# Early-fusion transformer block on one Trainium2 core: the latent's high half laid on both halves of the partitions, two up products per tile in place of three

## The edit

The down weights are given twice over, side by side (256x128 in place of 256x64), so that the down product leaves the latent on partitions 0 to 63 and again on 64 to 127. ScalarE writes the high half of all 128 partitions directly from the bank, and then the float32 latent of 64 partitions, in place of the latent first and its rounding from the first result. The up weights' high half stands on partitions 0 to 63 of `wu_c` and their low half on 64 to 127. One product of 128 rows is then high times high plus high times low. The second product has 66 rows: the latent's low half against the weights' high half, and two rows of ones against the two halves of the up bias. In the first stage there are more instructions to build these weights and two small transfers of the bias halves. The diff, cut; what is left out gives the tiles and semaphores of the new names, and doubles the loads of the down bias and of `wu`:

```diff
@@ -105,15 +105,16 @@
         inw_h, inw_l = halves("inw", [P, KC, 3 * D])
         outw_h, outw_l = halves("outw", [P, KC, D])
         wq_h, wq_l = halves("wq", [P, KC, D])
-        wd_h, wd_l = halves("wd", [P, KC, LAT])
-        wu_h, wu_l = halves("wu", [LAT + 1, 2 * D])
+        wd_h, wd_l = halves("wd", [P, KC, 2 * LAT])
+        wu_c = sb("wu_c", [P, 2 * D], F16)
+        wu_b = sb("wu_b", [LAT + 2, 2 * D], F16)
         wo_h, wo_l = halves("wo", [P, KC, D])
         wg_h, wg_l = halves("wg", [P, KC, E])
         we_h, we_l = halves("we", [P, KC, E, D])
         ls = sb("ls", [P, H])
         inv_ls = sb("inv_ls", [P, H])
         half_ls = sb("half_ls", [P, 2 * H])
-        bd_s = sb("bd_s", [LAT, 1])
+        bd_s = sb("bd_s", [P, 1])
         bv_h, bv_l = halves("bv", [P, KC, P])
         bvec = sb("bvec", [P, D])
         bo_s = sb("bo_s", [P, D])
...
@@ -132,8 +133,9 @@
         mv = sb("mv", [P, 2])
         kpad = sb("kpad", [P, H // 2, 4, HD])
         vaug = [sb(f"vaug{p}", [P, H, HD + 1]) for p in range(2)]
-        lat = sb("lat", [LAT + 1, P])
-        lat_h, lat_l = halves("lat", [LAT + 1, P])
+        lat = sb("lat", [LAT, P])
+        lat_h = sb("lat_h", [P, P], F16)
+        lat_l = sb("lat_l", [LAT + 2, P], F16)
         qraw = sb("qraw", [P, D])
         qpad = sb("qpad", [P, H, 32])
         v48 = [sb(f"v48_{p}", [P, 16, 48]) for p in range(2)]
...
@@ -286,7 +291,10 @@
                 sp.wait_ge(parts_ready, 3)
                 for k in range(3):
                     sp.dma_start(brow[k:k + 1, :], bias_p[k][:, :]).then_inc(brow_in, 16)
-                sp.wait_ge(brow_in, 16 * 3)
+                sp.wait_ge(bu_ready, 1)
+                sp.dma_start(wu_b[LAT:LAT + 1, :], bu_h[LAT:LAT + 1, :]).then_inc(brow_in, 16)
+                sp.dma_start(wu_b[LAT + 1:LAT + 2, :], bu_l[LAT:LAT + 1, :]).then_inc(brow_in, 16)
+                sp.wait_ge(brow_in, 16 * 5)
 
             @block.scalar
             def _(act):
...
@@ -327,7 +335,10 @@
                     for n in due.get(i, ()):
                         piece(n)
                     if i == WU_AT:
-                        nc.scalar.activation(wu_h[:, :], wu_s[:, :], ACT.Copy).then_inc(w_hi, 1)
+                        nc.scalar.activation(wu_c[0:LAT, :], wu_s[0:LAT, :], ACT.Copy)
+                        nc.scalar.activation(wu_b[0:LAT, :], wu_s[0:LAT, :], ACT.Copy)
+                        nc.scalar.activation(bu_h[LAT:LAT + 2, :], bu_s[LAT:LAT + 2, :], ACT.Copy)
+                        nc.scalar.activation(wu_t[LAT:P, :], wu_s[LAT:P, :], ACT.Copy).then_inc(w_hi, 1)
                 for i in range(IMG_TILES - XT, IMG_TILES):
                     keep(i)
 
...
@@ -450,7 +461,9 @@
                         piece(n)
                     if i == WU_AT:
                         dve.wait_ge(w_hi, 15)
-                        nc.vector.tensor_tensor(wu_l[:, :], wu_s[:, :], wu_h[:, :], ALU.subtract)
+                        nc.vector.tensor_tensor(wu_c[LAT:P, :], wu_s[LAT:P, :], wu_t[LAT:P, :], ALU.subtract)
+                        nc.vector.tensor_tensor(bu_l[LAT:LAT + 2, :], bu_s[LAT:LAT + 2, :], bu_h[LAT:LAT + 2, :],
+                                                ALU.subtract).then_inc(bu_ready, 1)
                 for i in range(IMG_TILES - XT, IMG_TILES):
                     take(i)
 
...
@@ -643,9 +656,8 @@
                 if real(i, 1):
                     pe.wait_ge(p_latl, i + 2)
                     wait(pe, f_kvt, i + 1)
-                    nc.tensor.matmul(b_kv[:, :], lat_h[:, :], wu_h[:, :], start=True, stop=False)
-                    nc.tensor.matmul(b_kv[:, :], lat_h[:, :], wu_l[:, :], start=False, stop=False)
-                    nc.tensor.matmul(b_kv[:, :], lat_l[:, :], wu_h[:, :], start=False, stop=True).then_inc(f_kv, 1)
+                    nc.tensor.matmul(b_kv[:, :], lat_h[:, :], wu_c[:, :], start=True, stop=False)
+                    nc.tensor.matmul(b_kv[:, :], lat_l[:, :], wu_b[:, :], start=False, stop=True).then_inc(f_kv, 1)
                 if real(i, 0):
                     settle(pe, c_in)
                     pe.wait_ge(f_prt, i + 1)
...
@@ -692,11 +704,10 @@
                 if real(i, 1):
                     act.wait_ge(f_down, i + 2)
                     wait(act, p_latl, i + 1)
-                    nc.scalar.activation(lat[0:LAT, :], b_down, ACT.Identity, bias=bd_s[:, :],
+                    wait(act, f_kv, i + 1)
+                    nc.scalar.activation(lat_h[:, :], b_down, ACT.Identity, bias=bd_s[:, :], scale=1.0 / WS)
+                    nc.scalar.activation(lat[:, :], b_down[0:LAT, :], ACT.Identity, bias=bd_s[0:LAT, :],
                                          scale=1.0 / WS).then_inc(f_lat, 1)
-                    act.wait_ge(f_lat, i + 2)
-                    wait(act, f_kv, i + 1)
-                    nc.scalar.activation(lat_h[:, :], lat[:, :], ACT.Copy).then_inc(f_lath, 1)
                 if real(i, -1):
                     act.wait_ge(f_x2, i)
                     wait(act, p_t2, i - 1)
...
@@ -837,9 +848,9 @@
                     nc.gpsimd.tensor_tensor(qpad[:, :, 0:HD], qraw[:, :].rearrange("p (h d) -> p h d", d=HD),
                                             bq_s[:, :].rearrange("p (h d) -> p h d", d=HD), ALU.add).then_inc(f_qpad, 1)
                 if real(i, 1):
-                    pool.wait_ge(f_lath, i + 2)
+                    pool.wait_ge(f_lat, i + 2)
                     wait(pool, f_kv, i + 1)
-                    nc.gpsimd.tensor_tensor(lat_l[:, :], lat[:, :], lat_h[:, :], ALU.subtract).then_inc(p_latl, 1)
+                    nc.gpsimd.tensor_tensor(lat_l[0:LAT, :], lat[:, :], lat_h[0:LAT, :], ALU.subtract).then_inc(p_latl, 1)
                 if real(i, -1):
                     pool.wait_ge(f_ss2, i)
                     nc.gpsimd.tensor_tensor(t2[:, :], ss2[:, :], rms_ws[:, :], ALU.add).then_inc(p_t2, 1)
...
@@ -1175,7 +1186,7 @@
         "head": columns(np.repeat(a["L0_attn_head_scale"].reshape(H), HD)),
         "out_w": a["L0_attn_out_w"].T,
         "g1": columns(a["L0_ffn_gamma1"]), "wq": a["L0_ffn_Wq"],
-        "wd": a["L0_ffn_Wdown"], "bd": a["L0_ffn_bdown"], "wu": a["L0_ffn_Wup"], "bu": a["L0_ffn_bup"],
+        "wd": np.concatenate([a["L0_ffn_Wdown"]] * 2, axis=1), "bd": a["L0_ffn_bdown"], "wu": a["L0_ffn_Wup"], "bu": a["L0_ffn_bup"],
         "wo": a["L0_ffn_Wo"], "g2": columns(a["L0_ffn_gamma2"]),
         "wg": a["L0_ffn_Wg"], "we": a["L0_ffn_We"],
         "ident_c": np.eye(P, dtype=np.float32),
```

More of the change, by code:

```diff
@@ L155, in build @@
         wq_s = sb1("wq_s", [P, KC, D])
-        wd_s = sb1("wd_s", [P, KC, LAT])
-        wu_s = sb1("wu_s", [LAT + 1, 2 * D])
+        wd_s = sb1("wd_s", [P, KC, 2 * LAT])
+        wu_s = sb1("wu_s", [P, 2 * D])
+        wu_t = sb1("wu_t", [P, 2 * D], F16)
+        bu_s = sb1("bu_s", [P, 2 * D])
+        bu_h, bu_l = halves1("bu", [P, 2 * D])
         wo_s = sb1("wo_s", [P, KC, D])
@@ L198, in build @@
         ls_min, bv_ready = sem("ls_min"), sem("bv_ready")
-        parts_ready, brow_in = sem("parts_ready"), sem("brow_in")
+        parts_ready, brow_in, bu_ready = sem("parts_ready"), sem("brow_in"), sem("bu_ready")
         consts_ready, link1, gains_ready, w_hi = sem("consts_ready"), sem("link1"), sem("gains_ready"), sem("w_hi")
@@ L230, in build @@
         pieces += [(wq_s, wq_h, wq_l, "g1", c, slice(0, D)) for c in range(KC)]
-        pieces += [(wd_s, wd_h, wd_l, "g1", c, slice(0, LAT)) for c in range(KC)]
+        pieces += [(wd_s, wd_h, wd_l, "g1", c, slice(0, 2 * LAT)) for c in range(KC)]
         pieces += [(wo_s, wo_h, wo_l, "one", c, slice(0, D)) for c in range(KC)]
@@ L273, in _ @@
                         load(wf_in, (wq_s[:, :, :], wq.rearrange("(c p) n -> p c n", p=P)),
-                             (wd_s[:, :, :], wd.rearrange("(c p) n -> p c n", p=P)), (wu_s[0:LAT, :], wu),
-                             (wu_s[LAT:LAT + 1, :], bu.unsqueeze(0)), (g1_s[:, :], g1), (g2_s[:, :], g2))
+                             (wd_s[:, :, :], wd.rearrange("(c p) n -> p c n", p=P)), (wu_s[0:LAT, :], wu), (wu_s[LAT:2 * LAT, :], wu),
+                             (bu_s[LAT:LAT + 2, :], bu.unsqueeze(0).to_broadcast([2, 2 * D])), (g1_s[:, :], g1), (g2_s[:, :], g2))
                     if i == 10:
                         load(wf_in, (wo_s[:, :, :], wo.rearrange("(c p) n -> p c n", p=P)),
-                             (wg_s[:, :, :], wg.rearrange("(c p) n -> p c n", p=P)), (bd_s[:, :], bd.unsqueeze(1)))
+                             (wg_s[:, :, :], wg.rearrange("(c p) n -> p c n", p=P)), (bd_s[0:LAT, :], bd.unsqueeze(1)), (bd_s[LAT:P, :], bd.unsqueeze(1)))
                     if i == 11:
@@ L311, in piece @@
                     if n == attn_pieces:
-                        act.wait_ge(wf_in, 16 * 9)
+                        act.wait_ge(wf_in, 16 * 11)
                         act.wait_ge(gains_ready, 2)
@@ L353, in _ @@
                 pool.wait_ge(consts_ready, 1)
-                nc.gpsimd.memset(lat[LAT:LAT + 1, :], 1.0).then_inc(consts_ready, 1)
```

(9 more changed lines are left out.)

## What the kernel has to compute

```python
h = einsum('bhid,oi,od->bho', x, weighted_sum, weight)       # image tokens
h = concatenate([h, txt], axis=1)
h = h + attn(layernorm(h))                                   # 16 heads of 16, over the batch axis
# then h = h + ffn(layernorm(h)):
hh = rmsnorm(x, gamma1)
q  = (hh @ Wq + bq).reshape(b, t, 16, 16)
kv = ((hh @ Wdown + bdown) @ Wup + bup).reshape(b, t, 16, 32)   # Wdown 256x64, Wup 64x512
k, v = split(kv, 2, axis=-1)
out = softmax(q k^T / 4) v            # per token, head against head
x  = x + (out @ Wo + bo)
h2 = rmsnorm(x, gamma2)
gate = softmax(h2 @ Wg + bg)
return x + einsum('btd,edf,bte->btf', h2, We, gate)          # 8 experts of 256x256
```

## Baseline

| | |
|---|---|
| median of three runs | 861.35 us |
| lowest, highest | 856.09, 862.39 us |
| the profiled execution's own time | 864.38 us |
| its span in the profile | 862.5 us |
| TensorE (PE) busy | 798.4 us, 93% of the span |
| VectorE (DVE) busy | 732.3 us, 85% |
| GpSimd (POOL) busy | 413.6 us, 48% |
| ScalarE (ACT) busy | 336.5 us, 39% |

### Profiler output for the unedited kernel

How to read it: one execution, slowest core, us unless ns; L and a number is a source line. 1 busy time by engine, 2 the same in 40 slices (tenths; PEclk the granted TensorE clock), 3 DMA queues, 4 the chain that set the end, 5 groups by cost and what they waited for, 6 DMA issues and landing times.

```text
span 862.5 us, 48730 instructions
## 1 busy us (share of the span) xinstructions
PE 798.4 (93%) x20385; PEld 523.0 (61%) x20385; DVE 732.3 (85%) x1701; ACT 336.5 (39%) x871; POOL 413.6 (48%) x1158
## 2 busy tenths in 40 slices
PE   4999879899999999877899999999999999999998
PEld 3888645666666666554556566656666666656664
DVE  5799467999999999964689999999999999999996
ACT  4577332444444444322333333333333333333331
POOL 1342155566666666672355445554455445544321
PEclk9999887999999999975699999999999999999999
DMA  9975000000000000000000000000000000000000
GB/s 323 331 236 156 1 3 3 2 0 0 0 0 0 0 0 0 2 3 2 3 17 9 13 12 12 12 6 12 12 12 6 12 12 12 12 6 13 13 16 19
DMA packets 16835, 28.13 MB, mean 33 GB/s; under 512 B 3569, under 2 KB 12097, under 8 KB 16776
## 3 DMA queue, kind: packets, MB, share of 16 engines
q1 hardware_dynamic: 16776, 27.29, 9.5%
HBM read 22.44 MB, written 4.83 MB: 32 GB/s over the span
## 4 chain that ended last, share of the span: by engine, by line
PE 52%; DVE 1%; issue 1%; ACT 0%; POOL 0%; DVEq 0%; ACTq 0%
PE bank L181 12%; PE bank L182 10%; PE bank L183 10%; PE bank L595 6%; PE bank L606 6%; PE bank L622 2%; PE bank L613 2%; PE bank L661 2%; PE bank L646 1%; PE bank L647 1%; PE bank L648 1%; PE bank L667 1%; DVE acc L755 0%; DVE sc L770 0%; DVE smax L767 0%
## 5 line engine op out<-in xcount | busy, mean ns | idle before, releaser
L755 DVE SCALAR_TENSOR_TENSOR acc<-bank,gate,acc 128x256 f32<-128x256 f32 x222 | 105.9, 477 | 12.7 <-PE bank L183 6.9
L181 PE MATMUL bank<-we_h,h_t_h 128*128 128x512 f16 x296 | 113.5, 383 | 0.5 <-DVE acc L755 0.4
L182 PE MATMUL bank<-we_l,h_t_h 128*128 128x512 f16 x296 | 112.3, 380 | 0.5 <-issue 0.5
L183 PE MATMUL bank<-we_h,h_t_l 128*128 128x512 f16 x296 | 112.2, 379 | 0.0
L181 PE MATMUL bank<-tokw_h,x_t_h 128*128 128x256 f16 x256 | 71.0, 278 | 11.8 <-DVE x_t_l L377 11.8
L182 PE MATMUL bank<-tokw_l,x_t_h 128*128 128x256 f16 x256 | 71.0, 277 | 0.0
L183 PE MATMUL bank<-tokw_h,x_t_l 128*128 128x256 f16 x256 | 71.0, 277 | 0.0
L606 PEld LDWEIGHTS bank<-pr_t,v 32*32 32x32 f32 x4736 | 48.6, 107 | 31.4 <-issue 31.4
L1085 POOL TENSOR_TENSOR rt<-rn 128x32 f32<-128x32 f32 x111 | 26.6, 240 | 78.3 <-DVE rn L1056 72.5
L595 PEld LDWEIGHTS bank<-kv_t,fq_t 32*32 32x32 f32 x4736 | 49.4, 108 | 17.3 <-issue 17.3
L595 PE MATMUL bank<-kv_t,fq_t 32*32 32x32 f32 x4736 | 57.7, 197 | 0.0
(11 more groups left out here) (205 smaller groups left out, 2256.8 us busy)
## 6 DMA issues: line engine op xcount, KB each, us to landing
xbuf<-in_x SPq DMA_DIRECT2D x32, 512.0 KB, 4.6
out<-res SPq DMA_DIRECT2D x36, 128.0 KB
we_s<-in_we SPq DMA_DIRECT2D x4, 512.0 KB, 5.1
inw<-in_in_w SPq DMA_DIRECT2D x1, 768.0 KB, 11.5
wrep<-in_w_rep SPq DMA_DIRECT2D x1, 512.0 KB, 4.4
h_all<-in_txt SPq DMA_DIRECT2D x1, 512.0 KB
wst<-in_wst_in SPq DMA_DIRECT2D x1, 256.0 KB, 2.8
outw<-in_out_w SPq DMA_DIRECT2D x1, 256.0 KB, 10.5
```

Of the source, the lines that this page charges most:

```text
L181: nc.tensor.matmul(dst, a_h(c), b_h(c), start=start and c == 0, stop=False)
L182: nc.tensor.matmul(dst, a_h(c), b_l(c), start=False, stop=False)
L183: last = nc.tensor.matmul(dst, a_l(c), b_h(c), start=False, stop=stop and c == chunks - 1)
L755: op = nc.vector.scalar_tensor_tensor(out=(res if e == E - 1 else acc)[:, :], in0=b_we[s % 2][:, k * D:(k + 1) * D], scalar=gate[p][:, e:e ...
```

## Measured

Change in run time: -1.0%.

| | before | changed | ratio, 95% interval |
|---|---|---|---|
| first comparison | 860.3 us (4 runs) | 851.11 us (848.05 to 851.75, 4 runs) | 0.9898 (0.9867 to 0.9929) |
| repeated | 859.36 us (11 runs) | 850.41 us (847.15 to 854.64, 6 runs) | 0.9897 (0.9862 to 0.9932) |

The account below looks back on a forecast made before the run. The prediction took TensorE to set the feed-forward pace, busy 120.83 of 121.5 us. Its terms, 8.1 - 1.1 - 0.5 = 6.5 us, led from 861.35 to 854.9 us, range 851.5 to 859.5 us.

Parts of the forecast that it names:

- the gate's wait: Feed-forward turn: with TensorE 0.22 us earlier, the gate waits for VectorE's low half; 0.03 us off per turn, 1.1 us in all.
- The gross gain: Feed-forward stage: one of three up products goes, each 0.22 us of the chain; over 37 tiles, 8.1 us.
- has room: Down product: operand grows from 64 to 128 columns, still streams at 0.06 us, so the loads fit at no cost.
- VectorE would follow: Start of the turn: VectorE waited 0.29 us for TensorE's results, so it should follow most of the way.
- The first stage: First stage: three more ScalarE passes over 512 elements and one on VectorE, with three buffers ahead of TensorE; costs 0.5 us.

## Review

### Why the prediction was right in direction and size, and wrong about the cause

The prediction forecast 854.9 us, in a range of 851.5 to 859.5 us, faster than before but most likely by less than 1%. Measured: 851.11 us, beside a before that now measured 860.3 us and not 861.35 us. The ratio of 0.9898 put on 861.35 us gives 852.6 us, inside the range; the bare 851.11 us lies 0.4 us under it. As a difference it is 9.2 us in place of 6.5 us. With 1.02% it lies by less than its interval beyond "within 1%", which had been given 0.75, in "faster by over 1%", which had 0.19. Direction and rough size came out; most of the argument for them did not. That they came out is in good part luck: the sum left out a stall of 0.22 us in each of 37 tiles, 8.1 us, and put the gate's wait 6.1 us too low, and the two nearly cancel.

**The main cause.** In the feed-forward loop the gain comes from the wider down product, not from the missing up product. A turn is the loop's work on one tile. With the down weights doubled and all three up products kept, 28 feed-forward turns took 333.86 us in place of 340.06 us, the changed kernel's 333.70 us to within 0.2 us, and the kernel ran at 0.9958 of the time before. With the one up product left out and the down product left narrow, they took 339.63 us and the ratio was 0.9994, no gain. Of the 1.0% that the changed kernel is faster, the wide down product alone gave 0.4%; the two together, with the latent made as before, gave 0.8%. The rest lies outside these turns and is only in part explained (see the end of this section).

**The gross gain, 0.22 us of up product in each of 37 tiles, 8.1 us.** The size of one product was right: each of the two that stay takes 0.21 or 0.22 us in the chain, at 128 and at 66 rows as at 65. That it comes off the turn was wrong: left out alone it took 0.05 us off every second turn and nothing off the others.

**The down product "has room".** The prediction read 0.06 us of a later down product and concluded that 128 columns cost nothing more. That is right, all six now take 0.06 us, but the step missed what stood beside that row. With an operand of 128x64 the first down product took 0.17 us and the first expert product behind it 0.32 us; with 128x128 they take 0.06 and 0.21 us. The 0.22 us of this stall per turn was never in the sum. The Trainium skill says in "TensorEngine Tiling (Array Packing)", section Tiling Modes, that changing the tiling mode drains TensorE; this case agrees, at 0.11 us for each change of form at full clock. That a change of form is what costs here is shown by the stall's going with the 64 columns; whether it is such a drain or another cost of the change, no run tells apart.

**The gate's wait, "a few hundredths per turn", 1.1 us in all.** The place and the releaser were right, the size was not. The wait gives back 0.20 us of a turn in the changed kernel (0.18 + 0.03 us in place of 0.01 us), over 36 turns 7.2 us; in every second turn it is 0.16 us at the gate product and 0.05 us behind it. The prediction compared the end of VectorE's low half, 629.59 us, with the end of the expert products, 629.86 us, and took the 0.27 us between as slack. But a gate product that starts on its operand's arrival needs 0.24 us itself, from the end of the low half to its own end: 620.62 to 620.86 us in the changed kernel, 612.14 to 612.38 us with the up product left out alone. Before it was 629.59 to 629.87 us, so TensorE could come only 0.04 us earlier before it had to wait, and the kernel before was almost at the edge. The prediction also held that VectorE would follow, as it had waited 0.29 us for TensorE at the start of the turn. The row names ScalarE's high half `on_t_h`, for which ScalarE had itself waited 0.67 us for TensorE's transposes. But these transposes stand behind the gate, and the gate now waits for VectorE: VectorE can follow only as fast as the round that it closes itself. And in every second turn it goes to that instruction without a wait.

**Why one saving counts and the other does not.** A turn is the longer of two things. TensorE's own work was 12.05 us, and each saving takes 0.22 us of it. The other is a round: gate, scores, VectorE's maximum, its work up to the low half of the second norm, and the gate again. With the narrow down product VectorE waits in this round, at the second pair of expert combinations, for TensorE's products, which stand right behind the down product; what is saved at the down product shortens the round too. The timeline of VectorE before (and below it that of the kernel with the wide down product alone, both in a turn of the shorter kind) shows the wait and its end:

```profile
608.46 0.69 DVE L767 TENSOR_REDUCE smax<-bank 128x16 f32<-128x512 f32 x1 [0.33 <-PE bank L595]
...
611.71 1.00 DVE L755 SCALAR_TENSOR_TENSOR acc<-bank,gate,acc 128x256 f32<-128x256 f32 x2 [0.23 <-PE bank L183]
...
616.99 0.36 DVE L804 TENSOR_TENSOR h_t_l<-bank,h_t_h 128x256 f16<-128x256 f32 x1
```

```profile
601.35 0.69 DVE L767 TENSOR_REDUCE smax<-bank 128x16 f32<-128x512 f32 x1 [0.30 <-PE bank L595]
...
604.38 1.00 DVE L755 SCALAR_TENSOR_TENSOR acc<-bank,gate,acc 128x256 f32<-128x256 f32 x2
...
609.66 0.36 DVE L804 TENSOR_TENSOR h_t_l<-bank,h_t_h 128x256 f16<-128x256 f32 x1
```

From the start of the maximum to the end of the low half it is 616.99 + 0.36 - 608.46 = 8.89 us before and 609.66 + 0.36 - 601.35 = 8.67 us with the wide down product, 0.22 us less; with two up products it is the same 8.89 and 8.66 us. From there over the gate and the scores to the next maximum it is 3.12 us in these turns wherever the gate waits. The up products stand behind the combination's operand and ahead of the gate, where VectorE runs without a wait; shortening TensorE there only makes it arrive at the gate earlier. So the round took 12.00 us with the narrow and 11.78 us with the wide down product, with two up products or three. The changed kernel's TensorE work is 12.05 - 0.44 = 11.61 us, and the round at 11.78 us hides the rest. With the low half made ahead of a reciprocal on VectorE the round got shorter, the turn on TensorE fell to 11.61 us, which is TensorE's own work, and the kernel to 0.9826 of the time before. With the wide down product alone TensorE's own work would be 12.05 - 0.22 = 11.83 us, and read on TensorE its turns are 11.82 and 12.02 us (598.47, 610.29 and 622.31 us); read on VectorE's addition of x2 the same turns are 11.79 and 12.05 us. There TensorE's work and the round are equally long to 0.01 us.

**The first stage, 0.5 us.** It cost nothing visible, though ScalarE had 1.6 us more work in the first 110 us: the last mixing products started at 98.5 us before and at 98.4 us after.

**What stays open.** The 28 turns explain 340.06 - 333.70 = 6.4 us of the 9 us. In the last four turns it is 43.56 against 42.80 us, and from there to the end 12.04 against 11.64 us. The last 0.4 us goes with the new way of making the latent, though no latent is made there: all five kernels with the old way show an idle time of 0.47 or 0.48 us on VectorE ahead of an expert combination in the last turn, and the profiles with the new way do not. First the kernel before, then the changed one:

```profile
855.45 0.48 DVE L755 SCALAR_TENSOR_TENSOR acc<-bank,gate,hx 128x256 f32<-128x256 f32 x1 [0.48 <-DVE gate L827]
```

```profile
841.87 0.48 DVE L766 SCALAR_TENSOR_TENSOR acc<-bank,gate,hx 128x256 f32<-128x256 f32 x1
```

Why is not shown. The rest lies ahead of the fifth turn, where the granted clock of TensorE, a mean over its two levels, is 0.60 before and 0.75 after (395 to 430 us), and where single executions of one kernel differ by microseconds: the first four turns took 51.50 us before, and 48.39 and 47.47 us in two executions of the changed kernel, but also 48.69 us, at a clock of 0.79, with an up product alone left out, which has no gain in time. It is not shown what share of that belongs to the change.

The wide down product alone gained 4.1 us by the times, where its turns say 6.2 us and the changed kernel gained 9 us on the same turns; the intervals of the two ratios, 0.9936 to 0.9979 and 0.9867 to 0.9929, do not overlap. So the missing up product or the new latent may be worth something outside the 28 turns. The clock has a part in it: the ten executions with the wide down product alone had a mean granted clock of 0.965, the ten of the changed kernel 0.969, and among the 36 executions of the kernel before in these comparisons 0.001 of clock goes with about 0.5 us. By this estimate 2 us of the 4 us between the two kernels are clock, and 2 us stay open.

### What to carry to other kernels

Before pricing what an engine saves, find the round through the other engines that closes the turn, and ask whether the saved instruction stands in it; two savings of 0.22 us on the busiest engine, 2.5 us apart in the turn, were worth 6.2 us and 0.4 us over 28 turns, each taken alone, 0.22 us and 0.02 us a turn. Read the first product after every change of operand form, not only the repeated ones: a padded operand that keeps the form can be cheaper than a small one. Slack between an operand's arrival and the end of the work in front of its user has to be measured against what the user needs to start, here 0.24 us from the operand to the end of a product that otherwise adds 0.03 us.

### What the runs showed of the hardware

A change between 128x64 and 128x128 operands costs TensorE 0.11 us each way at full clock (granted 1.00 from 600 to 721.5 us; 0.17 and 0.32 us in place of 0.06 and 0.21 us). Products of 128x512 with 65, 66 and 128 rows take the same 0.22 us and show no such cost behind full operands. A late operand also costs TensorE more at the end of the program's loop than elsewhere: with the narrow down product, 12.24 us against 12.05 us in the other turns, and 12.05 us in both once VectorE made the operand earlier. How early it comes seems to matter: there it ended about 0.5 us ahead of the end of the expert products in front of the gate, and in the changed kernel with the same move only 0.3 us ahead, and its turns stayed at 11.58 and 11.80 us.
